# Preparing the down weights one head later, and a shorter lag in the second half of the opening projections

### What does this kernel compute?

```python
q, k, v = (proj(wq), proj(wk), proj(wv))          # x @ w.T, split into 16 heads
q, k = apply_rope(q, k, sin, cos)
att = softmax(einsum('bhqd,bhkd->bhqk', q, k) / sqrt(HD))
y = einsum('bhqk,bhkd->bhqd', att, v) ... @ wo.T
x = _layernorm(x + y)
W = (wq.astype(float32) - 128.0) * scale[:, None]  # gate, up and down weights
x = _layernorm(x + qlinear(silu(gate(x)) * up(x), down))
```

### Which lines change?

All preparation of down weights moves by one head: from heads 1 to 11 to heads 2 to 12, with the loads ahead of it and the stores behind it. In the opening, the order of the first half's steps is kept, but its second pair is finished before the first pair of the second half begins; in the second half the second pair follows by two steps in place of four. The number of matmuls, loads and stores is the same.

```diff
             wk_load(2)
-            g.wait_ge(pe_job, 2)
-            wp_load(0)
-            wp_load(1)
             for h in range(1, NH - 1):
...
                 wq_load(h + 1)
+                if 3 <= h <= 13:
+                    wp_store(2 * (h - 3))
                 if 2 <= h <= 12:
-                    wp_store(2 * (h - 2))
-                if 2 <= h <= 11:
-                    wp_load(2 * (h - 1))
+                    wp_load(2 * (h - 2))
                 g.wait_ge(pe_job, JOB_OF["V", h, 3] + 1)
                 wv_load(h + 1)
+                if 3 <= h <= 13:
+                    wp_store(2 * (h - 3) + 1)
                 if 2 <= h <= 12:
-                    wp_store(2 * (h - 2) + 1)
-                if 2 <= h <= 11:
-                    wp_load(2 * (h - 1) + 1)
+                    wp_load(2 * (h - 2) + 1)
...
-            LAG = 4
-            for step in range(2 * NDI + LAG):
-                half, di = divmod(step - LAG, NDI)
-                if step == LAG:
+            def first_pair(half, di):
+                if di == 0:
+                    t.wait_ge(wk_ld[0], 16)
+                    t.wait_ge(wv_ld, 16)
+                    if half == 1:
+                        t.wait_ge(act_pro, 4)
+                pro_pair((WK[0], WV), 0, half, di)
+
+            def second_pair(half, di):
+                if di == 0:
                     t.wait_ge(wq_ld[0], 16)
                     t.wait_ge(wk_ld[1], 16)
-                if step == LAG + NDI:
-                    t.wait_ge(dve_pro, 4)
-                if step >= LAG:
-                    pro_pair((WQ[0], WK[1]), 4, half, di)
-                half, di = divmod(step, NDI)
-                if step == 0:
-                    t.wait_ge(wk_ld[0], 16)
-                    t.wait_ge(wv_ld, 16)
-                if step == NDI:
-                    t.wait_ge(act_pro, 4)
-                if step < 2 * NDI:
-                    pro_pair((WK[0], WV), 0, half, di)
+                    if half == 1:
+                        t.wait_ge(dve_pro, 4)
+                pro_pair((WQ[0], WK[1]), 4, half, di)
+
+            for di in range(NDI):
+                if di >= 4:
+                    second_pair(0, di - 4)
+                first_pair(0, di)
+            for di in range(NDI - 4, NDI):
+                second_pair(0, di)
+            for di in range(NDI):
+                if di >= 2:
+                    second_pair(1, di - 2)
+                first_pair(1, di)
+            for di in range(NDI - 2, NDI):
+                second_pair(1, di)
...
-                if 1 <= h <= 11 and r in (5, 6, 8, 9, 20, 21, 22, 24):
+                if 2 <= h <= 12 and r in (5, 6, 8, 9, 20, 21, 22, 24):
...
-                if 1 <= h <= 11 and r in (13, 14, 16, 17):
-                    w_operands(2 * (h - 1), (0, 13, 14, 16, 17).index(r))
-                if 1 <= h <= 11 and r in (26, 28, 29, 30):
-                    w_operands(2 * (h - 1) + 1, (0, 26, 28, 29, 30).index(r))
+                if 2 <= h <= 12 and r in (13, 14, 16, 17):
+                    w_operands(2 * (h - 2), (0, 13, 14, 16, 17).index(r))
+                if 2 <= h <= 12 and r in (26, 28, 29, 30):
+                    w_operands(2 * (h - 2) + 1, (0, 26, 28, 29, 30).index(r))
```

More of the change, by code:

```diff
@@ L879, in _ @@
                 r = s % 32
-                if 1 <= h <= 11 and r in (5, 6, 8, 9, 20, 21, 22, 24):
+                if 2 <= h <= 12 and r in (5, 6, 8, 9, 20, 21, 22, 24):
                     u, c = divmod((5, 6, 8, 9, 20, 21, 22, 24).index(r), 4)
-                    u += 2 * (h - 1)
+                    u += 2 * (h - 2)
                     rw = WPR[u % 2][:, c * 1024:(c + 1) * 1024]
```

### What did one profiled run look like?

The page is one execution under the profiler, slowest core; times in us unless marked ns, Lnnn a source line. Parts: engine busy times, 40 slices in busy tenths (PEclk is TensorE's granted clock), DMA queues, the critical chain, the costliest instruction groups (busy, mean ns, idle before and its releaser), DMA issues.

```text
span 3053.2 us, 43258 instructions; the slowest of 8 cores (3029.3 to 3053.2 us)
## 1 busy us (share of the span) xinstructions
PE 2956.2 (97%) x13792; PEld 1334.0 (44%) x13792; DVE 2073.7 (68%) x2642; ACT 1113.5 (36%) x1419; POOL 467.2 (15%) x486
## 2 busy tenths in 40 slices
PE   6799999999999998999999999999999999999987
PEld 2344444444444443444444444444444444444433
DVE  1677778888887676437888888888888840115666
ACT  0566666666765555222222222222222211111022
POOL 1000000001000000001333333323333310001110
PEclk9999999999999999999999999999999999999998
DMA  9557767877764556995886656666696644446686
GB/s 156 73 87 140 140 128 135 137 130 129 157 127 78 77 88 163 230 256 141 151 153 127 126 121 124 125 133 123 126 223 125 127 115 152 152 152 207 207 246 240
DMA packets 232841, 444.74 MB, mean 146 GB/s; under 512 B 91056, under 2 KB 146608, under 8 KB 212784
## 3 DMA queue, kind: packets, MB, share of 16 engines
q0 software_dynamic: 46240, 218.65, 41.0%
q1 hardware_dynamic: 184656, 210.76, 25.6%
q10 hardware_dynamic: 1728, 12.58, 1.0%
HBM read 455.42 MB, written 126.75 MB: 191 GB/s over the span
## 4 chain that ended last, share of the span: by engine, by line
PE 86%; DMA 7%; DVE 3%; issue 1%; ACT 1%; POOL 0%; SPq 0%; DVEq 0%; ACTq 0%; POOLq 0%
PE PS L650 17%; PE PS L816 14%; PE PS L742 7%; PE PS L718 6%; PE PS L667 6%; PE PS L793 5%; PE PS L804 5%; PE PS L799 5%; PE PS L785 5%; PE PS L778 5%; PE PS L768 5%; PE PS L772 5%; DMA AB<-AB 4%; PE PS L622 2%; DMA AB<-x1f 1%
## 5 line engine op out<-in xcount | busy, mean ns | idle before, releaser
L650 PE MATMUL PS<-AB 128*128 128x512 bf16 x2816 | 690.1, 380 | 1.2 <-DVE AB L1035 1.2
L865 ACT ACTIVATE AB<-PS 128x1024 bf16<-128x1024 f32 x512 | 523.7, 1025 | 375.8 <-PE PS L667 346.3
L816 PE MATMUL PS<-AB 128*128 128x512 bf16 x2464 | 538.8, 382 | 15.7 <-DMA AB<-a_sp 13.5
L1086 DVE TENSOR_TENSOR AB<-AB 128x1024 f32<-128x1024 f32 x384 | 468.5, 1220 | 123.4 <-ACT AB L865 116.3
L650 PEld LDWEIGHTS PS<-AB 128*128 128x128 bf16 x2816 | 271.7, 98 | 321.7 <-issue 5.3
L816 PEld LDWEIGHTS PS<-AB 128*128 128x128 bf16 x2464 | 242.2, 98 | 312.2 <-issue 26.1
L908 ACT COPY AB<-PS 128x512 f32<-128x512 f32 x264 | 154.1, 586 | 542.8 <-PE PS L768 399.5
L718 PE MATMUL PS<-AB 128*128 128x512 bf16 x1024 | 307.0, 382 | 18.6 <-DMA AB<-AB 14.0
L667 PE MATMUL PS<-AB 128*128 128x512 bf16 x1024 | 307.1, 382 | 0.0
L1250 DVE TENSOR_TENSOR AB<-AB,PS 128x512 f32<-128x512 f32 x88 | 59.4, 684 | 247.5 <-PE PS L816 242.4
L742 PE MATMUL PS<-AB 128*128 128x512 bf16 x1024 | 221.3, 379 | 0.0
(11 more groups left out here) (97 smaller groups left out, 3018.0 us busy)
## 6 DMA issues: line engine op xcount, KB each, us to landing
AB<-wg_c POOLq DMA_DIRECT2D x44, 1024.0 KB, 10.3
AB<-wu_c POOLq DMA_DIRECT2D x44, 1024.0 KB, 9.4
a_sp<-AB SPq DMA_DIRECT2D x44, 896.0 KB, 8.4
AB<-w_sp SPq DMA_DIRECT2D x77, 512.0 KB, 6.4
AB<-a_sp SPq DMA_DIRECT2D x154, 256.0 KB, 3.8
w_sp<-AB POOLq DMA_DIRECT2D x22, 1280.0 KB, 14.2
AB<-wd_c POOLq DMA_DIRECT2D x22, 1024.0 KB, 12.6
AB<-rl_sp SPq DMA_DIRECT2D x64, 256.0 KB, 6.3
```

The lines of the kernel that those rows point to most:

```text
L650: mm = t.matmul(bank(6 + G % 2)[:, 0:512], w[:, di * 128:(di + 1) * 128], XT[:, di * 2048 + c * 512:di * 2048 + (c + 1) * 512], start=(di ...
L816: return t.matmul(bank(bk)[:, 0:512], AS[(n * NKG + kg) % NAS][:, o * 512 + tt * 128:o * 512 + (tt + 1) * 128], WS[(n // 2 * NKG + kg) % N ...
L865: sc.activation(P[u % NP], bank(2 * (u % 2), 2)[:, 0:1024], AF.Exp, bias=-C_SHIFT, scale=ASCL).then_inc(act_exp, 1)
L1086: v.tensor_tensor(ACC[m % 2], ACC[m % 2], P[s % NP], AL.add).then_inc(dve_acc, 1)
```

### How fast was the old version?

| | before |
|---|---|
| median of 3 runs | 3043.61 us (3042.93 to 3044.5) |
| profiled execution, its own time | 3054.76 us |
| span of the slowest core in it | 3053.2 us (cores 3029.3 to 3053.2) |
| TensorE busy | 2956.2 us (97%) |
| VectorE busy | 2073.7 us (68%) |
| ScalarE busy | 1113.5 us (36%) |
| chain that ended last | TensorE 86%, DMA 7%, VectorE 3% |

### Did it help?

Run time stayed within half a per cent, down by 0.48%.

The changed kernel's undisturbed executions took 3026.97 to 3031.93 us (median 3030.4) against 3042.93 to 3046.75 us before; the ratio is 0.9952, with a 95% interval of 0.9939 to 0.9964, so about 14.6 us less (11.0 to 18.6).

What follows compares the result with a forecast made beforehand. TensorE was taken as the limit over the attention. Gains of 4 us (opening) and 11.5 us (head 0), less nothing certain, made 15.5 us off 3043.6: 3028 us predicted, range 3020 to 3037.

Steps and rivals of the forecast that it cites:

- 11 to 12 us for head 0: Head 0: with the down weights' loads gone, TensorE's 9.70 us wait and slow restart go; 11.5 us in the sum.
- its 4 us: Opening projections: gain of about 4 us, with about 1 us of waiting left there and 0.4 us at the end.
- the two waits at the border of the halves: Opening: TensorE waits 2.18 us for ScalarE's copies of the first pair's banks, 1.34 us for VectorE's of the second pair's.
- the slow matmuls behind the first: Opening, after the first wait: 28 matmuls take 7.89 us instead of 6.1, about 1.8 us at half the clock.
- up to 2 us for stores that now meet the output weights' loads: End of the preparation: stores move beside the output weights' loads, expected to cost TensorE at most 2 us.
- in head 1 the same loads ran before without a wait: Head 1 and later: the same loads were already there without a wait like head 0's.

### Why was the prediction right, and where only its sum was right?

**The main cause.** The kernel became 14.6 us faster mainly because two loads of down weights no longer run in head 0; that is worth about 11 us of it, by the two measures below. There they shared the 16 DMA engines with the broadcast of the softmax reciprocals; VectorE stood 8.7 to 12.6 us before the broadcast on every core, the operand of the key sums came late behind it, and TensorE waited 7.8 to 11.7 us and then ran its next matmuls at a granted clock of 0.50, the lower of its two levels (1.2 GHz; 142.8 to 146.5 us on the slowest core, 1.44 us for three matmuls that take 0.81). With the loads away the broadcast lands after 3.5 to 5.6 us in place of 12.1 to 22.9 (medians of the cores, 100 to 140 us), and the 2 KB of reciprocals on their way out to memory, the step before it, after 2.1 to 3.3 in place of 8.9 to 11.1. Putting only these two loads back, with all computation left where the change had put it, brought the wait back and cost 10.7 us at the seventh key sums; the ratios say 10.7 us too, but with intervals that just touch, so that agreement is partly luck. The prediction's 11 to 12 us for head 0 stands against 11.6 measured from the second to the fourth key sums.

**The total.** Predicted 3028 us, 15.5 us less; measured a median of 3030.4 us and a ratio that gives 14.6 us less. That the sum came so near is in part luck: the opening gave less than its 4 us, and waits went elsewhere that the prediction had not counted on (below).

**The opening: right by itself, wrong in the sum.** The prediction took 4 us from the two waits at the border of the halves and from the slow matmuls behind the first. The slow matmuls stood on two of the eight cores only (7.78 and 7.89 us for the 28; 6.20 on the six others); even so TensorE ended the opening 3.9 us earlier, and with the new order alone the first key sums did come 4.3 us earlier. But in the changed kernel they came only 0.3 us earlier. The step that failed is the bare addition of the opening's 4 us to head 0's 11.5: it took head 0's queue of loads to be the same but for the two that leave it. They had held back the load of head 2's query weights, which waits for nothing of head 0, only for the end of the opening. Without them it started at 84.2 us in place of 110.9 (slowest core of each kernel) and joined two projection loads beside head 0's value transposes; these took 12.1 to 14.2 us in place of 7.8 to 10.2, and TensorE waited 3.1 to 5.1 us for them. With that one load held back as before, the wait shrank to 0 to 2.0 us and the first key sums came 3.4 us earlier. So the change won the opening's time and spent most of it again in head 0. At the seventh key sums, late in head 1, the new order alone led by 6.1 us and the moved preparation alone by 10.6; together they led by 12.8, not 16.7, so on top of the moved preparation the new order was worth 2.2 us.

**The shorter lag.** It has a small share in that wait: the transposes begin when the first pair's last banks are copied, and with a lag of two that is eight matmuls, 1.7 us, nearer to the end of the opening. With the old order and the early query load the wait was 1.2 to 3.6 us, with the new order 3.1 to 5.1, though the transposes took as long (12.1 to 14.4 and 12.1 to 14.2 us).

**The end of the preparation.** The prediction set up to 2 us for stores that now meet the output weights' loads. No such cost shows, rather a small gain. Before, four loads of output weights started at 999.28 us directly behind a projection load, and a value product waited for its transposes (timeline of the kernel before, slowest core):

```profile
998.67 0.53 POOL L493 DMA_DIRECT2D AB<-wv_c  x1 [28.03 <-PE PS L650]
999.28 2.12 POOL L496 DMA_DIRECT2D AB<-wo_T  x4
...
1016.50 0.67 PE L718 MATMUL PS<-AB 128*128 128x512 bf16 x2 [3.14 <-DMA AB<-AB]
```

After, the last unit's stores stand there, and the loads wait for them (timeline of the changed kernel, slowest core):

```profile
984.17 0.57 POOL L493 DMA_DIRECT2D AB<-wv_c  x1 [25.74 <-PE PS L657]
...
1001.29 2.19 POOL L496 DMA_DIRECT2D AB<-wo_T  x4 [14.94 <-DMA w_sp<-AB]
```

Waits for transposes between 998 and 1017 us, 2.0 to 3.6 us on five cores before (0.2 on a sixth) and 2.3 to 3.3 on four cores with the opening's order alone, have no counterpart at the start of that head on any core of the changed kernel, of the one with the old order of the opening, or of the one with the query load held back. The waits of 0.6 to 1.4 us that a few of their cores show one head later are no larger than those of the kernels with the old place (0.2 to 1.5). This is read from the traces; no run isolated it.

**The loads' new place.** The prediction took it that in head 1 the same loads ran before without a wait. That was not quite so: before, TensorE waited 0.6 to 4.2 us on all eight cores for the transposes at the start of head 2; in the changed kernel it is 0 to 3.9 us. With the two loads put back into head 0, and so none in head 1, the four cores read show no such wait, and the 10.7 us by which that kernel was behind are 6.4 at the ninth key sums; at the last key sums before the output product they are 11.2 again, as these cores wait for transposes later on. So the new place is better than head 0, and not free.

**What stays open.** How much the later transposes' waits matter to the slowest core: after head 0, before the output product, they came to 1.1 to 14.0 us on the cores of the kernel before and 0.5 to 6.6 after, so the profiles' ends differ more (3053.2 to 3028.1) than the timed kernels do. The 2.8 us won at the seventh key sums by holding the query load back do not show in the kernel's time: 0.9940 with an interval of 0.9914 to 0.9965, against 0.9952 with 0.9939 to 0.9964. In the profiled executions they are 0.9 us at the ninth key sums and 0.1 at the last before the output product, so that holding it pays is not shown.

### What carries over to other kernels?

Where a small transfer on a short chain (a broadcast of reciprocals, a transpose) shares the DMA engines with large loads, try another place for the loads, and see what they meet there; the stall need not carry the transfer's name, as here, where TensorE's wait for the broadcast showed as a wait for VectorE. And a wait that is removed from an in-order queue moves everything behind it: follow what it held back and find where that now lands. Holding it where it was can bring the lost time back there, but whether the kernel keeps it has to be measured. Gains at two neighbouring places can be added only if the second still begins as it did.

### What did the runs show of the hardware?

The value transposes' time goes by the loads in flight and hardly by their own size: the quickest transpose of the same kernel landed 2.4 us after its issue on every core, while head 0's, issued by SyncE's queue, took 0.1 to 0.3 us longer than the last of the two GpSimd loads beside them on the eight cores before (issue to landing 8.1 beside 7.9, 10.2 beside 10.0), and about 4 us more with a third load in flight. The Trainium skill, page "DMA: Bandwidth & Descriptors", section "Issuing engines are not separate DMA queues", says that transfers started by the scalar, sync or gpsimd engine end up on the same 16 DMA engines and interleave; the rows of head 0 agree, 8 to 11 us with two loads beside the transposes and 12 to 14 us with three.

A stall of one engine can hide another's limit: with the transposes in time, VectorE's operand is late again at the first two key sums (2.25 and 1.10 us on one core with the query load held), as it was before the change (2.26 and 1.24), while the changed kernel shows none at the first, because TensorE had waited already.
